# A three-layer interaction network on one core: rotated rows on ScalarE's queue, low passes held back, indices in quarters

**Profiler page.** One profiled execution on the slowest core, in us unless ns is written; L12 is line 12 of the kernel. 1 busy time (PEld: TensorE's weight loads), 2 busy tenths in 40 slices (PEclk: granted clock), 3 DMA queues, 4 the chain that ended last, 5 costly groups with the idle time before them and its releaser, 6 DMA issues.

```text
span 2962.2 us, 34907 instructions
## 1 busy us (share of the span) xinstructions
PE 2531.0 (85%) x8424; PEld 1613.5 (54%) x8424; DVE 2206.9 (75%) x1943; ACT 1409.0 (48%) x1571; POOL 2130.5 (72%) x1332
## 2 busy tenths in 40 slices
PE   0788889888988988898898989889888888889989
PEld 0445555555555555565555555555555555556655
DVE  0677878787777787778787777878778787888772
ACT  1344544544444454544455454445445445554544
POOL 6667777776867867787786778777677877765650
PEclk9889999999999999999999999999999999999999
DMA  3867777776776877777777777777778777777740
GB/s 78 180 153 166 181 157 160 169 168 150 171 159 151 175 163 159 170 163 171 154 174 160 158 173 163 168 153 175 153 163 182 161 157 166 167 166 167 178 107 0
DMA packets 146688, 466.00 MB, mean 157 GB/s; under 512 B 37576, under 2 KB 52040, under 8 KB 138957
## 3 DMA queue, kind: packets, MB, share of 16 engines
q1 hardware_dynamic: 126622, 459.94, 68.7%
q0 software_dynamic: 19968, 5.15, 1.8%
HBM read 455.11 MB, written 9.84 MB: 157 GB/s over the span
## 4 chain that ended last, share of the span: by engine, by line
DMA 42%; DVE 18%; issue 14%; SPq 10%; PE 7%; POOL 2%; DVEq 1%; ACT 1%; POOLq 0%; ACTq 0%
DMA x0rot<-x0rows 18%; DMA x0rows<-x0stack 18%; DVE prod L563 7%; SPq L365 7%; DVE lo L318 6%; DMA ids_sb<-ids 5%; DVE ps_v L563 3%; DVE prod L543 2%; PE ps_z L762 2%; POOL lo L318 2%; SPq L351 1%; PE ps_z L787 1%; PE ps_z L791 1%; SPq L334 1%; DVEq L289 0%
## 5 line engine op out<-in xcount | busy, mean ns | idle before, releaser
L318 POOL TENSOR_TENSOR lo<-prod,hi 128x1024 fp32r<-128x1024 f32 x576 | 1374.0, 2388 | 598.8 <-ACT hi L662 367.9
L787 PE MATMUL ps_z<-hi,w_lo 128*128 128x512 f32 x1920 | 969.4, 505 | 138.6 <-ACT direct L655 135.2
L563 DVE TENSOR_TENSOR prod<-x0rep,maps 128x1024 f32<-128x1024 f32 x896 | 1049.0, 1214 | 36.2 <-DMA x0rep<-x0rows 31.9
L762 PE MATMUL ps_z<-prod,w_sb 128*128 128x512 f32 (+1 forms) x2176 | 1053.0, 610 | 14.3 <-DVE prod L543 14.3
L791 PE MATMUL ps_z<-lo,w_hi 128*128 128x512 f32 x1920 | 645.2, 418 | 215.1 <-POOL lo L318 121.0
L662 ACT ACTIVATE hi<-ps_v 128x1024 fp32r<-128x1024 f32 x384 | 393.7, 1025 | 870.9 <-DVE ps_v L563 850.7
L787 PE MATMUL ps_z<-hi,w_hi 128*128 128x512 f32 x1920 | 779.8, 406 | 0.0
L662 ACT ACTIVATE hi<-prod 128x1024 fp32r<-128x1024 f32 x576 | 606.3, 1057 | 314.7 <-DVE prod L563 305.0
L435 POOL DMA_INDIRECT emb<-tbl,ids_sb x624 | 599.5, 961 | 143.7 <-issue 108.4
L762 PEld LDWEIGHTS ps_z<-prod,w_sb 128*128 128x128 f32 (+1 forms) x2176 | 427.2, 196 | 357.7 <-issue 300.4
L543 DVE TENSOR_TENSOR prod<-ps_x,x0rot 117x1024 f32<-117x1024 f32 (+1 forms) x256 | 277.4, 1085 | 410.4 <-DMA x0rot<-x0rows 409.0
(11 more groups left out here) (54 smaller groups left out, 381.5 us busy)
## 6 DMA issues: line engine op xcount, KB each, us to landing
x0rep<-x0rows SPq DMA_DIRECT2D x1280, 256.0 KB, 7.0
x0rot<-x0rows SPq DMA_DIRECT2D x189, 546.0 KB
emb<-tbl,ids_sb POOLq DMA_INDIRECT x624
x0rows<-x0stack SPq DMA_DIRECT2D x64, 78.0 KB
x0rows<-x0stack SPq DMA_DIRECT2D x64, 42.0 KB
x0rep<-w_split SPq DMA_DIRECT2D x1, 1920.0 KB, 8.1
logits<-logit SPq DMA_DIRECT2D x15, 128.0 KB, 11.9
x0rep<-logits SPq DMA_DIRECT2D x1, 1920.0 KB, 7.7
```

Source lines behind the costliest of these rows:

```text
L318: op(lo[:, split_slot(q, c, k, LOS), :, :], product_of(q, c, k), hi[:, split_slot(q, c, k, HIS), :, :].bitcast(F32), ALU.subtract).then_in ...
L563: nc.vector.tensor_tensor(out, pair(parity, j), twice(maps), ALU.mult) \
L762: last = nc.tensor.matmul(z[:, :], w[0:rows, tile, :], x[0:rows, i, :], start=first and i == 0, stop=final and i == len(tiles) - 1)
L787: nc.tensor.matmul(z[:, :], w[:, row, i, :], hi[:, hi_slot, i, :], start=j == 0 and i == 0 and w is w_lo, stop=False)
```

**Timings so far.**

- time, median of 3: 2962.42 us (2961.41 to 2965.9)
- profiled execution: 2964.76 us, its span 2962.2 us
- TensorE (PE) busy: 2531.0 us, 85%
- VectorE (DVE) busy: 2206.9 us, 75%
- GpSimd (POOL) busy: 2130.5 us, 72%
- ScalarE (ACT) busy: 1409.0 us, 48%
- granted TensorE clock, mean: 0.956
- DMA, share of 16 engines: 68.7% in SyncE's hardware queue; 466.00 MB, mean 157 GB/s

**Reference program.**

```python
e = jnp.stack([tbl_0[ids[:, 0]], ..., tbl_38[ids[:, 38]]], axis=1)   # (2048, 39, 16)
x0 = xk = e
for idx, (W, b) in enumerate(params):          # W: (39, 39 or 64, 128)
    z = jnp.einsum('bhd,bkd,hks->bsd', x0, xk, W) + b[None, :, None]
    z = jax.nn.relu(z)
    if idx != n_layers - 1:
        half = z.shape[1] // 2
        xk = z[:, :half, :]
        direct.append(z[:, half:, :])
    else:
        direct.append(z)
logit = jnp.sum(jnp.concatenate(direct, axis=1), axis=-1)
...
h = jnp.concatenate([z, dense_ctx], axis=1)
h = jnp.maximum(h @ W_top1 + b_top1, 0.0)
h = jnp.maximum(h @ W_top2 + b_top2, 0.0)
y = h @ W_top3
```

**Patch.** Stores and rotated transfers are issued by ScalarE, at fixed items of its own order. The transposes and the places of ScalarE's copies and relus among the items move, as does the mix of layer 0 with layer 2. TensorE makes the two low passes of a split item after the next item's passes. The indices of a tile come in four transfers with semaphores of their own. VectorE makes a low part 3 items after its product instead of 4. In `step`, `head` is the item at which layer 2 begins.

```diff
-SPREAD_PLACE = 5
-TRANSPOSE_PLACE = 17
-STACK_PLACE = 22
-DIRECT1_PLACE = 0
-RELU2_PLACE = 5
+SPREAD_PLACE = 6
+TRANSPOSE_PLACE = 13
+STACK_PLACE = 18
+ROT_PLACE = 23
+DIRECT1_PLACE = 2
+RELU2_PLACE = 1
 MAPS1_PLACE = 5
-DIRECT0_PLACE = 6
-GATHER_PLACE = 2
-SUM_PLACE = 8
-EARLY = 21
-LAG = 4
+DIRECT0_PLACE = 5
+GATHER_PLACE = 3
+SUM_PLACE = 7
+QUARTERS = [range(F * i // 4, F * (i + 1) // 4) for i in range(4)]
+LAG = 3
...
-MID = "T0T0T00"
+MID = "TT0T000"
...
         @block.sync
...
-            def replicate(n, parity, then=False):
+            def replicate(n, parity):
...
-                if then:
-                    store_rows(n + 1, 1 - parity)
-                    rotations(n + 1, 1 - parity)
...
-            def load_ids(t):
-                sp.wait_ge(s_gather, 16 * F * t)
-                sp.nop(nofuse=True)
-                sp.dma_start(ids_sb[:, :], ids[bass.ds(t, 1), :, :].rearrange("o p f -> (o p) f")) \
-                    .then_inc(s_ids, 16)
+            def load_ids(t, i):
+
+                first, fields = QUARTERS[i][0], len(QUARTERS[i])
+                if not isinstance(t, int) or t > 0:
+                    sp.wait_ge(s_gather[i], 16 * fields * t)
+                    sp.nop(nofuse=True)
+                sp.dma_start(ids_sb[:, first:first + fields],
+                             ids[bass.ds(t, 1), :, first:first + fields].rearrange("o p f -> (o p) f")) \
+                    .then_inc(s_ids[i], 16)
...
             with sp.Fori(0, BT - 2) as t:
-                load_ids(t + 2)
-                for q in range(2, Q):
-                    step(t, q)
+                step(t, 2)
+                load_ids(t + 2, 3)
+                step(t, 3)
+                load_ids(t + 3, 0)
                 step(t + 1, 0)
+                load_ids(t + 3, 1)
                 spill(t)
                 step(t + 1, 1)
+                load_ids(t + 3, 2)
...
         def _(act):
...
                     if k == place(items, STACK_PLACE) and ahead:
                         stack_copy(c + 2)
+                        store_rows(act, c + 2, q % 2)
+                    if k == place(items, ROT_PLACE) and ahead:
+                        rotations(act, c + 2, q % 2)
...
         def _(pe):
...
+            def low_passes(c, q, k, done):
+
+                layer, j, _ = items_of(c)[k]
+                z, row = (ps_z0, ps_z1, ps_z2)[layer], split_row(layer, j)
+                lo_slot = split_slot(q, c, k, LOS)
+                wait_lo(pe, c, k)
+                for i in range(2):
+                    last = nc.tensor.matmul(z[:, :], w_hi[:, row, i, :], lo[:, lo_slot, i, :],
+                                            start=False, stop=j == I1 - 1 and i == 1)
+                last.then_inc(s_used, done)
...
-                for k in range(len(items)):
+                held = None
+                for k, (layer, j, kind) in enumerate(items):
...
-                    contract(c, q, k)
+                    ends = j == (I0 if layer == 0 else I1) - 1 or k == len(items) - 1
+                    if held is not None and ends and kind == WHOLE:
+                        low_passes(c, q, held, 1)
+                        held = None
+                    contract(c, q, k, held is None)
+                    if held is not None:
+                        low_passes(c, q, held, 1 if kind != WHOLE else 2)
+                        held = None
+                    if kind != WHOLE:
+                        held = k
+                        if ends:
+                            low_passes(c, q, k, 1)
+                            held = None
```

More of the change, by code:

```diff
@@ L233, in dlrm_tower @@
         ps_h1 = (ps_v[:, 0, :], ps_v[:, 1, :], maps1[:, :], maps2[:, :])
-        s_ids = sem("s_ids")
+        s_ids = [sem(f"s_ids{i}") for i in range(4)]
         s_cin_w = sem("s_cin_w")
@@ L244, in dlrm_tower @@
         s_rep = [sem(f"s_rep{j}") for j in range(I1)]
-        s_gather = sem("s_gather")
+        s_gather = [sem(f"s_gather{i}") for i in range(4)]
         s_w0 = sem("s_w0")
@@ L320, in make_lo, with store_rows, rotations @@
                ALU.subtract).then_inc(done, 1)
+        def store_rows(eng, n, parity):
+            eng.wait_ge(s_stack, n + 1)
+            eng.nop(nofuse=True)
+            if not isinstance(n, int) or n > 1:
+                eng.wait_ge(s_prod, upto(n - 2, I1 - 1))
+                eng.nop(nofuse=True)
+            for at_row, rows in ((0, F), (F, ROWS - F)):
+                eng.dma_start(x0rows[parity, at_row:at_row + rows, :], x0stack[0:rows, :]).then_inc(s_store, 16)
+        def rotations(eng, n, parity):
+            eng.wait_ge(s_store, 32 * (n + 1))
+            eng.nop(nofuse=True)
+            if not isinstance(n, int) or n > 0:
+                c = n - 2
+                eng.wait_ge(s_prod, upto(c, at(c, 0, I0 - 1)))
+                eng.nop(nofuse=True)
+            start = isinstance(n, int) and n == 0
+            groups = ((0, 2, s_rot_start), (2, T0 - 2, s_rot)) if start else ((0, T0, s_rot),)
+            for first, tiles, landed in groups:
+                for i in range(ROT):
+                    rows = x0rows[parity, T0 * i + first:T0 * i + first + 1, :]
+                    rows = bass.AP(rows.tensor, rows.offset, [[CHUNK, F], [1, tiles * CHUNK]])
+                    eng.dma_start(x0rot[F * i:F * (i + 1), first:first + tiles, :].rearrange("p a n -> p (a n)"),
+                                  rows).then_inc(landed, 16)
@@ L322, in _ @@
         @block.sync
         def _(sp):
-            def store_rows(n, parity):
-                sp.wait_ge(s_stack, n + 1)
-                sp.nop(nofuse=True)
[L329 to L352, removed]
@@ L375, in spill @@
                 sp.dma_start(logits[:, :, bass.ds(P * t, P)], logit[:, :, :]).then_inc(s_spill, 16)
-            def load_ids(t):
-                sp.wait_ge(s_gather, 16 * F * t)
-                sp.nop(nofuse=True)
-                sp.dma_start(ids_sb[:, :], ids[bass.ds(t, 1), :, :].rearrange("o p f -> (o p) f")) \
-                    .then_inc(s_ids, 16)
+            def load_ids(t, i):
[6 more added lines that the diff above has]
+                    .then_inc(s_ids[i], 16)
             def step(t, q):
                 c = Q * t + q
-                replicate(c + 1, (q + 1) % 2, items_of(c + 1) is not LAST_ITEMS)
-            sp.dma_start(ids_sb[:, :], ids[0]).then_inc(s_ids, 16)
+                replicate(c + 1, (q + 1) % 2)
+            for i in range(4):
+                load_ids(0, i)
             for dst, src in ((stage, w_split.rearrange("p (k g) m -> p k g m", g=2)),
@@ L394, in _ @@
                 sp.dma_start(dst, src).then_inc(s_mlp_c, 16)
-            load_ids(1)
+            for i in range(4):
+                load_ids(1, i)
             sp.wait_ge(s_wlo, 1)
-            store_rows(0, 0)
-            rotations(0, 0)
-            replicate(0, 0, then=True)
+            store_rows(sp, 0, 0)
+            rotations(sp, 0, 0)
+            replicate(0, 0)
+            store_rows(sp, 1, 1)
+            rotations(sp, 1, 1)
             step(0, 0)
+            load_ids(2, 0)
+            load_ids(2, 1)
             step(0, 1)
+            load_ids(2, 2)
             with sp.Fori(0, BT - 2) as t:
-                load_ids(t + 2)
-                for q in range(2, Q):
-                    step(t, q)
+                step(t, 2)
+                load_ids(t + 2, 3)
+                step(t, 3)
+                load_ids(t + 3, 0)
                 step(t + 1, 0)
+                load_ids(t + 3, 1)
                 spill(t)
                 step(t + 1, 1)
+                load_ids(t + 3, 2)
             for q in range(2, Q):
@@ L431, in _, with gather @@
         def _(pool):
-            def gather(t, fields):
+            def gather(i, fields):
                 for f in fields:
@@ L436, in gather @@
                         emb[:, f, :], None, tables[f][:, :],
-                        bass.IndirectOffsetOnAxis(ap=ids_sb[:, f:f + 1], axis=0)).then_inc(s_gather, 16)
+                        bass.IndirectOffsetOnAxis(ap=ids_sb[:, f:f + 1], axis=0)).then_inc(s_gather[i], 16)
             def lane_sums(t, q):
@@ L468, in lane_sums, with step @@
                                        lanesum[:, :, 0:P], lanesum[:, :, P:half], ALU.add).then_inc(s_add, 1)
-            def step(t, q, tile=None, fields=()):
+            def step(t, q, tile=None, i=None):
                 c = Q * t + q
@@ L476, in step @@
                 start, summed = GATHER_PLACE if q == 2 else 0, SUM_PLACE
-                fields = list(fields)
+                fields = list(QUARTERS[i]) if tile is not None else []
                 for n, k in enumerate(mine):
@@ L480, in step @@
                         lane_sums(*((t, q - 1) if q else (t - 1, Q - 1)))
-                    if n == start and fields and not (isinstance(c, int) and c < 2):
-                        pool.wait_ge(s_ids, 16 * (tile + 1))
+                    if n == start and fields:
+                        pool.wait_ge(s_ids[i], 16 * (tile + 1))
```

(44 more changed lines are left out.)

**Outcome.** The edit cost 6.7% of the run time.

The changed kernel took 3162.91 us (median of 4, 3151.56 to 3165.81), the kernel before 2961.91 us beside it: a ratio of 1.067, 95% interval 1.064 to 1.0699. It became slower by 201 us, where 206 us less was forecast.

What follows compares the result with a forecast made beforehand. Bound by a loop through a transfer (replication, store, rotated rows in SyncE's queue), TensorE next. About 65% of TensorE's 317.1 us of waits, 206 us, comes back: 2962 - 206 = 2756, say 2755 us, range 2680 to 2860.

Steps and rivals of the forecast that it cites:

- 206 us less: Whole kernel: about 65% of TensorE's 317.1 us of waits comes back, taking 2962 us to about 2755 us.
- the 22.6 us of store and rotated rows: Transfers of 10.13 and 12.43 us, moved from behind SyncE's replication to ScalarE's queue, start about 33 us before use.
- the wait named: VectorE's wait for x0rot, 332.6 us in 60 times, 5.5 us per chunk, should go.
- The rival named in it: ScalarE waits for s_store at item 23, delaying each following hi some 3 us: about 3025 us; chance of slower 0.07.
- the store's 10.13 us: Store on ScalarE's queue: takes 10.13 us or more beside the replication, with ScalarE waiting five items (9 us) after it.
- GpSimd's 169.3 us for ids_sb: GpSimd's wait for indices, 12 us per tile of 128 samples, taken away by loading quarters.
- TensorE's 125.6 us for relu2's read: TensorE's wait for relu2 to read ps_z2; relu2 four places earlier releases it before TensorE's item 17.
- a gain of the forecast kind: Low passes held back an item give GpSimd and VectorE 1.4 to 1.7 us more, covering most of TensorE's short waits.
- three waits that sum to 317.1 us: TensorE's waits: 125.6 us for relu2's read of ps_z2, 121.0 and 70.5 us for low parts.
- 2645 us if all of them went: Whole kernel: about 2645 us if all of TensorE's 317.1 us of waits went.
- taken as fixed: TensorE's busy time stays, since no arithmetic is removed; it was 1222.42 us of 1400.

**Why the prediction was wrong.**

**The cause.** The kernel became 201 us slower because the three transfers of rotated rows (546 KB each, 1.68 MB) were issued at the same moment as the replication of the last row pairs of the next chunk, from a second queue, and shared the DMA engines with them. The last pair, needed at item 6 of the next chunk, landed after 21.6 us; the slowest such transfer in the same stretch (1400 to 1500 us) took 11.0 us before. The rotated rows were needed only at item 12. VectorE waited up to 11.4 us at a time for the last pairs, 658.5 us in all in the 2600 us between 200 and 2800 us of the span (24.9 us before), and TensorE behind it 365.2 us for low parts that VectorE could not get to (70.5 before).

Three runs took the collision away from the changed kernel. With nothing else altered than the rotated transfers being issued four items later on the same queue it took 2582.28 us. With them put back on SyncE's queue directly behind the replication it took 2614.43 us. With a seventh of their bytes at the unchanged place, which leaves part of the computation out, it took 2540.13 us. A fourth run brought the collision in: the kernel before, with the move of stores and rotated transfers (and of the transposes and copies ahead of them) as its only change, took 3100.0 us, slower by 143 us (3100.0 - 2957.1). So the cause is shown from both sides. The rest of the 201 us came with the other parts of the change, through more of the same wait; why there was more is open.

The Trainium skill, DMA: Bandwidth & Descriptors, in "Issuing engines are not separate DMA queues", says that transfers of different issuing engines run on the same 16 DMA engines and interleave. The trace of the changed kernel agrees: between 1503.3 and 1517.3 us it has 113 packets of SyncE's queue and 117 of ScalarE's, at a DMA share of 0.86 over 1503 to 1517 us.

**The step that failed.** The prediction said that the 22.6 us of store and rotated rows would start some 18 items before their use, and that VectorE's wait would therefore go. That was right for the wait named: 332.6 us for x0rot became none in the stretch. What the sum lacked was a term for what the earlier transfers push aside. Before, two things kept the rotated rows away from the last pairs: they stood behind them in one queue, and SyncE held them back until the store had landed, as its own rows of before show.

```profile
1489.79 1.88 SPq L365 DMA_DIRECT2D x0rep<-x0rows  x3
1491.95 0.65 SPq L334 DMA_DIRECT2D x0rows<-x0stack  x2
1502.63 1.13 SPq L351 DMA_DIRECT2D x0rot<-x0rows  x3
```

The order and the 10.7 us (1502.63 - 1491.95) were read only as a cost. The change gave up both at once. Keeping either would have been enough: with the rotated transfers 0.55 us behind the last pair in one queue the kernel took 2614.43 us, and with them four items later on the second queue 2582.28 us.

The page before gave the parts of the missing term: 7.3 MB per chunk (466 MB in 64 chunks), pairs of two 256 KB transfers issued up to the very end of the chunk, and head pairs whose buffers are free for only seven items. At the 196 to 242 GB/s of the two stretches of the changed kernel in which the DMA engines were full (1490 to 1510 us), 1.68 MB take an estimated 7 to 9 us, to be added to whatever shares the engines with them; the slowest transfer became 10.6 us slower (21.6 - 11.0). TensorE's share of the loss can be followed in the totals: its idle time grew from 431 to 593 us (span less busy), and its busy time from 2531 to 2570 us; 162 and 39 make the 201.

**The rival named in it.** A slower result was put down to ScalarE standing still for the store at item 23. It fell. The rival took the store's 10.13 us from the trace before; in the changed kernel the rotated transfers that wait for the store were issued 6.5 us after it in the chunk looked at (1490.98 and 1497.44), while ScalarE's engine worked on without a pause from 1496.39 to 1498.15. And with ScalarE waiting and issuing at the same item, but with a seventh of the bytes, the kernel took 2540.13 us. The time of that rival (3025 us) was on the right side for a wrong reason.

**What was right.** VectorE's wait for x0rot went. So did GpSimd's 169.3 us for ids_sb, and this belongs to the quarters of indices: with the transfers moved and the indices loaded as before, 116.6 us of it stayed in the same stretch. TensorE's 125.6 us for relu2's read between 200 and 2800 us are gone too, but the forward move of the relu is not shown to be the reason: with the transfers moved and the relu at its old place they were 5.9 us. With the rotated transfers out of the way, four items later, TensorE waited 65.4 us for GpSimd's low parts between 200 and 2500 us, against 119.7 us before in the same stretch. So a gain of the forecast kind existed, and was covered by the collision.

**The size of it.** It was mis-sized as well: 206 us were forecast from 65% of three waits that sum to 317.1 us, with 2645 us if all of them went, and with the rotated transfers four items later the kernel took 2582.28 us, 375 us less than the one before (2957.1 - 2582.28). The terms of the profiled runs: TensorE's idle time 431 to 161 us, 270 us less, and its busy time 2531 to 2419 us, 112 us less. The second was taken as fixed. The granted clock went from a mean of 0.956 to 0.995, and the mean of a float32 pass from 610 to 595 ns, of a w_hi pass over hi from 406 to 395 ns. That is 2.5 and 2.7%, which on 2531 us would be some 65 us (an estimate). The order of the passes differs too, and what it does to the busy time was not measured by itself. Between kernels with one order of passes the busy time also rose with the idle time: 2531 to 2563 us at 431 and 533 us idle (kernel before, and before with the transfers moved), 2419 to 2570 us at 161 and 593 us idle (changed kernel with the rotated transfers four items later, and as it was).

In a chunk of the changed kernel where TensorE was busy 2.05 of 9 us, the granted clock of that stretch was 0.80 and of the next 7 us 0.53, near the lower of its two levels (1.2 and 2.4 GHz), and four float32 passes took 3.62 us where they took 1.88 us at 1.00; the mean of the run was 0.908.

**What stays open.** Why the last pair lost somewhat more than the estimate for the bytes is not fully told: the packets of the two queues came about one for one, 4 KB against 14 KB, and over 1503 to 1517 us the engines moved 160 GB/s together, less than the 236 GB/s of 1503 to 1513 us in the run with one queue. Whether the mix of sizes makes them slower was not tried. Nor is it known why the other parts of the change made the collision worse, or how much of the gain without it belongs to the held low passes and how much to the places.

**What to carry to other kernels.**

Before a transfer is moved forward or to another queue, list what is in flight at the new moment and when each of them is needed; a second queue gives no second set of DMA engines, and it takes away the order that one queue gave. A place behind the urgent transfers in their queue, or a later moment, keeps a large transfer from colliding with them; here either was enough, and four items made 581 us. A wait in front of a transfer can have the same effect without being meant to. When two queues share the engines, look at the packet sizes as well as at the bytes. And look at an in-order engine behind the late transfer: work that does not need it, like VectorE's low parts here, is late as well. Last, a wait that is gone from the list was not always cured: another one may stand in front of it.

**What was not expected of the hardware.**

Two queues with work shared the DMA engines about packet by packet, at both sizes that were run: in one chunk of the changed kernel 113 packets of 4 KB against 117 of 14 KB in 14.0 us. So the queue with small packets got 0.46 of 2.14 MB, though its work was the more urgent. With packets of 2 KB in place of the 14 KB ones, 130 against 117 passed in 4.1 us. The slowest 256 KB transfer in a stretch of 100 us took 21.6 us from issue to landing beside the second queue; ahead of the same bytes in one queue it took 13.7 us, and with the rotated rows four items later 10.9 us. TensorE's busy time went along with its idle time: 2570 us with 593 us of idle time, 2531 with 431, 2419 with 161, for the same 8424 matmuls, at mean granted clocks of 0.908, 0.956 and 0.995.
